# A fused conv-attention, Nystrom attention and MoE kernel: the pseudoinverse by squares of R alone, its factors applied to W

### Which function is being tuned?

```python
kernel_1 = softmax(q @ k_l^T)      # 1024 x 128, for each sample and head
kernel_2 = softmax(q_l @ k_l^T)    # A: 128 x 128
kernel_3 = softmax(q_l @ k^T)      # 128 x 1024
Ak = A^T / (n1 * ninf)
for _ in range(6):
    Ak = Ak @ (2 I - A @ Ak)
attn = kernel_1 @ (Ak @ (kernel_3 @ v))
```

### What does the change do?

X is no longer formed. TensorE squares R alone (128 columns for each head), and the five squares are kept in tiles of their own. The six factors (I + R^(2^k)) are applied to W instead, for a team of four heads at a time: four products of W of a head (32 columns) with the power of R fill four column groups of one 128 x 128 result, which VectorE copies out (`factor_out`), TensorE transposes (`factor_turned`), and VectorE adds to W (`factor_added`). Team 0 takes its six steps in slots 5 to 7, two in each. Team 1 takes its six steps after slot 8, one after the other; halves of the query projections and halves of the first transposes and scores of kernel_1 stand between them. A then multiplies the finished W.

```diff
-        RX = part(6, 2).rearrange("p (g h r m) -> p g h r m", g=NG, h=GH, r=2)
+        by_head = lambda ap: ap.rearrange("p (g h m) -> p g h m", g=NG, h=GH)
+        A_sb = by_head(part(6))
+        later_powers = sb("later_powers", [P, PINV_ITERS - 2, HEADS * M])
+        R_pow = [by_head(part(7)), by_head(part(23))] + [by_head(later_powers[:, k, :]) for k in range(PINV_ITERS - 2)]
...
-        pieces = [(p, g, None) for p in ("scores", "transpose") for g in range(NG)]
-        pieces += [(p, None, None) for p in ("norm 1", "norm inf", "spread")]
-        pieces += [("start", g, None) for g in range(NG)]
-        pieces += [(k, g, pair) for k in range(PINV_ITERS - 1) for g in range(NG) for pair in range(2)]
-        pieces += [(PINV_ITERS - 1, g, None) for g in range(NG)]
+        pieces = [(p, g) for p in ("scores", "transpose") for g in range(NG)]
+        pieces += [(p, None) for p in ("norm 1", "norm inf", "spread")]
+        pieces += [("start", g) for g in range(NG)]
+        pieces += [(k, g) for k in range(PINV_ITERS - 1) for g in range(NG)]
         n_pieces = len(pieces)
-        POWERS = pieces.index((0, 0, 0))
+        POWERS = pieces.index((0, 0))
         slot_pieces = {0: pieces[2:6], 1: pieces[6:POWERS]}
-        slot_pieces.update({h: pieces[POWERS + 4 * (h - 2):POWERS + 4 * (h - 1)] for h in range(2, NT)})
-        assert n_pieces == POWERS + 4 * (NT - 3) + NG
-
-        PIECE_BANK = {n + 1: (7, 1)[n] if n < NG else (1, 6)[n % 2] if n < POWERS else (7, 6, 1)[(n - POWERS) % 3]
+        slot_pieces.update({k + 2: pieces[POWERS + NG * k:POWERS + NG * (k + 1)] for k in range(PINV_ITERS - 1)})
+
+        PIECE_BANK = {n + 1: (7, 1)[n] if n < NG else (1, 6)[n % 2] if n < POWERS else (7, 6)[(n - POWERS) % 2]
                       for n in range(n_pieces)}
-        PIECE_BANK.update({n_pieces - 1: 1, n_pieces: 1})
+
+        TEAM = GH
+        TEAMS = HEADS // TEAM
+        TEAM_BANK = (1, 0)
+        FACTOR_OPS = 2 * PINV_ITERS
+        team_factors = {s: (2 * (s - 5), 2 * (s - 5) + 1) for s in range(5, NT)}
 
...
+                def query_part(k, c):
+
+                    g, half = k % NG, k // NG
+                    if c == 0 and k == 0:
+                        pe.wait_ge(pinv_in, i * NG + 2)
+                    elif c == 0 and k == 2:
+                        pe.wait_ge(factor_read, i * TEAMS * FACTOR_OPS + FACTOR_OPS)
+                    elif c == 0:
+                        pe.wait_ge(q_ready, i * 4 + k)
+                    mm = pe.matmul(PS[:, Q_BANK[k], :], wT_qkv[:, c, g * P:(g + 1) * P], xT[:, c, half * 512:half * 512 + 512],
+                                   start=c == 0, stop=c == KC - 1)
+                    if c == KC - 1:
+                        mm.then_inc(q_mm, 1)
+
                 def queries(k):
-
-                    g, half = k % NG, k // NG
-                    if k == 0:
-                        pe.wait_ge(pinv_in, i * NG + 2)
-                    elif k == 2:
-                        pe.wait_ge(pinv_ev, (i + 1) * n_pieces)
-                    else:
-                        pe.wait_ge(q_ready, i * 4 + k)
-                    project(Q_BANK[k], [wT_qkv[:, c, g * P:(g + 1) * P] for c in range(KC)], P, half, xT).then_inc(q_mm, 1)
+                    for c in range(KC):
+                        query_part(k, c)
...
-                    elif p < PINV_ITERS - 1:
-
-                        for h in (2 * pair, 2 * pair + 1):
-                            o = (h % 2) * 2 * M
-                            mm = pe.matmul(bank[:, o:o + 2 * M], RX[:, g, h, 0, :], RX[:, g, h].rearrange("p r m -> p (r m)"),
-                                           start=True, stop=True)
                     else:
+
                         for h in range(GH):
-                            mm = pe.matmul(bank[:, h * M:(h + 1) * M], RX[:, g, h, 0, :], RX[:, g, h, 1, :], start=True, stop=True)
+                            mm = pe.matmul(bank[:, h * M:(h + 1) * M], R_pow[p][:, g, h, :], R_pow[p][:, g, h, :], start=True, stop=True)
                     mm.then_inc(pinv_mm, 1)
 
+                def factor(q, k):
+
+                    before = (i * TEAMS + q) * FACTOR_OPS + 2 * k
+                    if k == 0:
+                        pe.wait_ge(pr_used, i * UNITS + NT + TEAM * (q + 1))
+                    else:
+                        pe.wait_ge(factor_read, before)
+                    pe.wait_ge(pinv_ev, i * n_pieces + (piece_no[(k - 1, NG - 1)] if k else POWERS))
+                    for j in range(TEAM):
+                        n = PLACE[TEAM * q + j]
+                        mm = pe.matmul(PS[HD * j:HD * j + HD, TEAM_BANK[q], 0:M], W_sb[:, TEAM * q + j, :],
+                                       R_pow[k][:, n // GH, n % GH, :], start=True, stop=True, tile_position=(0, HD * j))
+                    mm.then_inc(factor_mm, 1)
+
+                def factor_turned(q, k):
+
+                    pe.wait_ge(factor_read, (i * TEAMS + q) * FACTOR_OPS + 2 * k + 1)
+                    pe.transpose(PS[:, TEAM_BANK[q], P:2 * P], Z_turned, ident[:]).then_inc(factor_mm, 1)
 
                 for s in range(NT + 1):
                     mine = slot_pieces.get(s, [])
@@ -1124,50 +1151,82 @@
                     for k in range(2):
                         if s < NT:
                             turn_probs(NT + s, k)
+                    if s in team_factors:
+                        factor(0, team_factors[s][0])
                     if s == NT - 1:
                         pe.wait_ge(q_ready, i * 4 + 2)
                     for k in range(2):
                         if s < NT:
 
                             scores(NT + s + 1, k)
+                    if s in team_factors:
+                        factor_turned(0, team_factors[s][0])
                     if s == 1:
                         bulk_done(15)
+                    if s == NT:
+                        for k in range(2):
+                            scores(2 * NT + 1, k)
+                        factor_turned(0, PINV_ITERS - 1)
                     if 1 <= s <= NT:
                         values(NT + s - 1)
-                    if s == NT - 1:
-                        for k in range(2):
-                            scores(2 * NT + 1, k)
-                    if s == NT:
-                        inverse_piece(*pieces[-1])
+                    if s in team_factors:
+                        factor(0, team_factors[s][1])
                     if s == 0:
                         queries(0)
-                    for piece in mine[0:2] if s < NT - 1 else mine[0:1]:
-                        inverse_piece(*piece)
+                        for piece in mine[0:2]:
+                            inverse_piece(*piece)
+                    else:
+                        for piece in mine[0:1]:
+                            inverse_piece(*piece)
                     if s == 1:
                         queries(1)
-                    for piece in mine[2:]:
+                    if s in team_factors and s < NT - 1:
+                        factor_turned(0, team_factors[s][1])
+                    for piece in mine[2 if s == 0 else 1:]:
                         inverse_piece(*piece)
 
...
                 def head_values(hs):
-                    pe.wait_ge(pr_used, i * UNITS + NT + hs[-1] + 1)
+                    pe.wait_ge(factor_read, (i + 1) * TEAMS * FACTOR_OPS)
                     for h in hs:
                         n = PLACE[h]
-                        mm = pe.matmul(PS[:, 0, n * HD:(n + 1) * HD], RX[:, n // GH, n % GH, 1, :], W_sb[:, h, :],
+                        mm = pe.matmul(PS[:, 0, n * HD:(n + 1) * HD], A_sb[:, n // GH, n % GH, :], W_sb[:, h, :],
                                        start=True, stop=True)
                     return mm
 
                 finish(2 * NT - 1)
-                queries(2)
+                turn_probs(2 * NT, 0)
+                factor(1, 0)
+                query_part(2, 0)
+                factor_turned(1, 0)
+                turn_probs(2 * NT, 1)
+                factor(1, 1)
+                query_part(2, 1)
+                factor_turned(1, 1)
+                scores(2 * NT + 2, 0)
+                factor(1, 2)
+                scores(2 * NT + 2, 1)
+                factor_turned(1, 2)
+                query_part(3, 0)
+                factor(1, 3)
+                turn_probs(2 * NT + 1, 0)
+                factor_turned(1, 3)
+                query_part(3, 1)
+                factor(1, 4)
+                turn_probs(2 * NT + 1, 1)
+                factor_turned(1, 4)
+                factor(1, 5)
+                scores(2 * NT + 3, 0)
+                factor_turned(1, 5)
                 head_values(range(HEADS)).then_inc(y_head_mm, 1)
+                scores(2 * NT + 3, 1)
                 for s in range(NT + 2):
-                    if s < NT:
+                    if 2 <= s < NT:
                         for k in range(2):
                             turn_probs(2 * NT + s, k)
                     for k in range(2):
```

(96 more changed lines are left out.)

### Where does the old version spend its time?

How to read it: one execution, slowest core, us unless ns; L and a number is a source line. 1 busy time by engine, 2 the same in 40 slices (tenths; PEclk the granted TensorE clock), 3 DMA queues, 4 the chain that set the end, 5 groups by cost and what they waited for, 6 DMA issues and landing times.

```text
span 932.1 us, 21048 instructions
## 1 busy us (share of the span) xinstructions
PE 876.8 (94%) x6733; PEld 682.5 (73%) x6734; DVE 535.2 (57%) x1553; ACT 446.6 (48%) x1013; POOL 366.7 (39%) x457
## 2 busy tenths in 40 slices
PE   7999989999999999999999998889999999999994
PEld 5566767565767666676756676678999999999983
DVE  4677748687756688674878785654652222222221
ACT  3624377633349553347672435935444444444430
POOL 3340003161223143222313222355776666676764
PEclk9999999999999999999999999989999999999998
DMA  4100000300000210000142005296544443333330
GB/s 125 47 1 1 1 2 35 103 1 1 1 1 2 83 54 1 2 1 2 35 148 91 2 1 173 73 337 153 74 79 68 70 66 63 57 66 59 59 55 3
DMA packets 49771, 51.23 MB, mean 55 GB/s; under 512 B 12832, under 2 KB 42912, under 8 KB 49696
## 3 DMA queue, kind: packets, MB, share of 16 engines
q0 software_dynamic: 16768, 19.01, 12.8%
q1 hardware_dynamic: 30608, 31.11, 10.4%
q10 hardware_dynamic: 2320, 0.14, 0.2%
HBM read 33.13 MB, written 19.06 MB: 56 GB/s over the span
## 4 chain that ended last, share of the span: by engine, by line
PE 72%; DVE 11%; issue 5%; DMA 5%; ACT 3%; POOL 2%; SPq 1%; ACTq 0%; POOLq 0%; DVEq 0%
PE PS L729 12%; PE PS L1212 12%; PE PS L1223 11%; PE PS L1112 8%; PE PS L766 6%; DVE neg_max L1480 3%; PE PS L845 3%; PE PS L917 3%; PE PS L839 3%; PE PS L938 3%; PE PS L834 3%; DMA out_dram<-low,row_of 2%; PE PS L1037 1%; DMA low<-rows_scratch,token_of 1%; PE PS L922 1%
## 5 line engine op out<-in xcount | busy, mean ns | idle before, releaser
L1480 DVE TENSOR_REDUCE neg_max<-PS 128x1 f32<-128x1024 f32 (+1 forms) x96 | 117.4, 1223 | 76.2 <-PE PS L845 34.3
L1212 PE MATMUL PS<-low 128*128 128x128 f32 x1264 | 155.4, 277 | 0.0
L2103 DVE TENSOR_SCALAR low<-PS,slot_gate 128x256 f32<-128x256 f32 x79 | 38.2, 484 | 196.2 <-PE PS L1223 121.8
L1223 PE MATMUL PS<-arena,low 128*128 x632 | 149.3, 379 | 0.0
L1212 PEld LDWEIGHTS PS<-low 128*128 128x128 f32 x1264 | 149.0, 193 | 0.2
L729 PE MATMUL PS<-ident,arena 128*128 128x128 f32 x1008 | 132.4, 275 | 11.5 <-ACT arena L1340 9.1
L729 PEld LDWEIGHTS PS<-ident,arena 128*128 128x128 f32 x1008 | 114.5, 143 | 32.9 <-issue 23.6
L1340 ACT COPY arena<-PS 128x1024 f32<-128x1024 f32 x96 | 98.4, 1025 | 82.8 <-PE PS L729 82.8
L1223 PEld LDWEIGHTS PS<-arena,low 128*128 128x128 f32 x632 | 114.1, 190 | 12.3
L1418 ACT ACTIVATE low<-PS 128x512 f32<-128x512 f32 x79 | 47.2, 597 | 155.8 <-PE PS L1212 155.7
L1327 ACT ACTIVATE arena<-PS,neg_max 128x1024 f32<-128x1024 f32 x64 | 71.4, 1115 | 71.8 <-DVE neg_max L1480 70.4
(11 more groups left out here) (280 smaller groups left out, 1371.6 us busy)
## 6 DMA issues: line engine op xcount, KB each, us to landing
arena<-in_L_ffn_W_dram SPq DMA_DIRECT2D x32, 512.0 KB, 6.8
out_dram<-t SPq DMA_DIRECT2D x4, 1024.0 KB, 9.2
arena<-in_x_dram SPq DMA_DIRECT2D x3, 1024.0 KB, 6.5
rows_scratch<-arena SPq DMA_DIRECT2D x4, 512.0 KB, 3.3
rows_scratch<-arena SPq DMA_DIRECT2D x8, 256.0 KB, 2.6
low<-rows_scratch,token_of POOLq DMA_INDIRECT x79, 2.9
out_dram<-low,row_of POOLq DMA_INDIRECT x79, 3.8
arena<-in_x_dram SPq DMA_DIRECT2D x2, 512.0 KB, 5.0
```

Of the source, the lines that this page charges most:

```text
L1212: mm = pe.matmul(PS[:, 2 + p, hc * P:(hc + 1) * P], w1_now[:, p, c * H + hc * P:c * H + (hc + 1) * P], xgT[:, p, c, :], start=c == 0, stop ...
L1223: mm = pe.matmul(PS[:, 6 + p, 0:D], hT[:, p, c, :], w2_sb[:, bass.ds(e * (HC * D) + c * D, D)], start=c == 0, stop=c == HC - 1)
L1480: dve.tensor_reduce(dst, src, AX.X, ALU.max, negate=True).then_inc(s_max, 1)
```

### How fast was the old version?

| | us |
|---|---|
| median of 3 runs (lowest, highest) | 935.43 (933.68, 936.04) |
| profiled execution, its span | 933.86, 932.1 |
| TensorE busy | 876.8 (94% of the span) |
| VectorE, ScalarE, GpSimd busy | 535.2, 446.6, 366.7 |
| products of R with [R, X], TensorE busy | 74.4, 320 instructions |
| one sample's slots 2 to 6 of kernel_3 (83.45 to 115.10), TensorE busy | 31.65 of 31.65 |

### Faster or slower?

New time over old: 1.0078, so slower.

The changed kernel took 941.39 us (median of 5 runs, 939.14 to 943.55) against 933.82 us for the kernel before (933.01 to 936.04). The ratio is 1.0078, with a 95% interval of 1.0067 to 1.0090. The forecast was 918.5 us.

The account below looks back on a forecast made before the run. TensorE was taken to bound the kernel where the change acts; 5.6 us a sample shed, 0.8 us given back, net 4.8 us, 19 us for four, less 2 us, gives 918.5 us (8 in 10: 911 to 927 us).

Parts of the forecast that it names:

- Slots 2 to 6 of kernel_3 shed 5.6 us a sample: Five slots of kernel_3 save about 5.6 us a sample: 1.45 each in 2 to 4, 0.6 each in 5 and 6.
- The stretch from slot 7 to the third unit of kernel_1 takes 21.5 us: Behind the slots, products with X go (2.0 us), eight factor steps come (3.6 us): 21.5 us, 0.8 us more.
- TensorE works through it at one speed: Tacit in the forecast: from slot 7 on, TensorE's work and idle time were summed with no term for a slower clock.
- 2 us taken off for the routing's scatters, in the last sample: Last sample: 2 us off the saving, as scatters running beside the slots may not keep up.
- The way to the other side, an uncovered chain at 36 us: Rival: team 1's chain not covered, 1.5 us more per step, 36 us on top, kernel near 954 us; slower: 0.06.

### Why was the prediction wrong?

It said faster, 918.5 us, and the kernel became slower, 941.39 us against 933.82 us. The main cause is that the change's own saving, 2.5 us in each of three samples, was outweighed by two costs that the prediction's sum did not hold. The larger is a stop in the second sample, in which the trace has no update of a semaphore by any engine or DMA for 5.7 us: it costs 8.9 us. With seven of GpSimd's scatters of the routing moved out of the shortened slots of that sample, and nothing else changed, the kernel took 935.82 us (6.8 us less by the ratios), and its trace, of an execution of 933.74 us, has no stop. The other is TensorE's clock, which falls to half behind the chain of the second four heads: it costs 2.3, 2.3 and 1.0 us in the first three samples. With three waits of TensorE at the end of the chain filled by dummy transposes the kernel took 931.94 us, though only in part by the clock, as the stop got 4.7 us shorter in that run as well and the fourth sample 4.1 us longer. With both changes together it took 928.34 us, faster than the kernel before by 0.7%.

By the traces the sum is 932.1 - 7.5 (three samples at 2.5) + 8.9 (the stop) + 5.6 (the clock) - 0.4 (the fourth sample) + 0.9 (ahead of the samples and behind them) = 939.6 us, the span of the changed kernel. The two costs do not explain the whole miss. Without them the kernel is still some 10 us above the 918.5 us of the prediction; most of that comes from a stretch that was counted too short, and from the fourth sample.

- **Slots 2 to 6 of kernel_3 shed 5.6 us a sample: right in the total, by two misses that cancel.** The five slots took 25.96 us after and 31.65 us before, 5.69 us less. Slots 2 to 4 shed 1.6 us each (forecast: 1.45), as they took 4.7 us, and slots 5 and 6, with the first four heads' factors, 0.3 and 0.5 us (forecast: 0.6 each). The prediction let the sequence of transposes, scores, maxima and exponential hold a slot at about 4.75 us; its own rows put the end of the exponential at 106.98 - 102.44 = 4.54 us. In the changed kernel TensorE is busy for 25.90 of the 25.96 us, so its own work still sets these slots.
- **The stretch from slot 7 to the third unit of kernel_1 takes 21.5 us: mis-sized, and the step that failed even at full clock.** With the waits filled it ran at a clock of 1.00 from 108.26 to 132.53 us, 24.3 us. The chain of the second four heads took 12.4 us, from the first transposes of kernel_1 to the product for Y (115.68 to 128.08), 7.4 us went by before it, with waits of 0.90 and 0.41 us, and 4.5 us behind it. The prediction priced each factor step at 0.45 us. With the six steps of the chain left out a sample is 3.8 us shorter, 0.63 us a step with its waits, so these six cost 1.1 us more than the 2.7 us of the sum; where the other 1.7 us went isn't separated. At full clock a sample gained 2.5 us (102.8 to 100.3 us) and not 4.8 us. What stands between the landmark projections and slot 2, which the sum left out, gave 0.8 us of it.
- **TensorE works through it at one speed: the step that turned the sign, together with the stop.** Every price was read at a granted clock of 1.00. Behind the chain the clock was at 0.50 for 6.8, 6.8, 3.4 and 6.8 us in the four samples. The prediction counted TensorE's idle time in this stretch as a cost of its own size only. Before the change 3.16 us of idle time among dense projections left the clock alone; after it 2.83 us of idle time, with the six thin factor products (32 columns of weights), did not. The Trainium skill, in "TensorE: Matmul & The Clock Gate", section "A second HAM failure mode: psum-queue depth-cycling", tells of a kernel whose TensorE idles briefly and often between groups of matmuls, so that the clock swings between its two levels. This case's trace agrees: the longest wait at the end of the chain is 0.61 us, and filling 1.4 us of such waits kept the clock at 1.00 behind the chain of each of the four samples.
- **2 us taken off for the routing's scatters, in the last sample: the right kind of danger, at the wrong place and too small.** The stop that went away with half of them moved cost 8.9 us in the second sample: the maxima that stood ready at 237.8 us began at 242.10 us, TensorE halted inside a group of squares, and the clock was at half for 10.2 us behind it. In the trace no semaphore update is recorded from 236.37 to 242.06 us. The last sample paid its price only once the clock had been kept up: then TensorE waited 3.1 us for GpSimd, whose gather waited for the scatters to land, and that sample took 113.8 us; with the scatters moved as well it took 111.9 us, against 110.1 us before the change.
- **The way to the other side, an uncovered chain at 36 us: it didn't happen.** The interleaved halves of projections, transposes and scores do cover the chain, but for two waits of 0.38 us in each sample. The time did end on the other side, by mechanisms that were not named.

### What carries over to other kernels?

Where a change replaces dense matmuls by a chain of thin ones with short waits, price it at both levels of TensorE's clock, and look for the granted clock behind the chain as well as inside it; a few dummy transposes in waits that are there anyway can cost nothing (with eleven of them in a sample the clock stayed up, the first sample became 2.4 us shorter, and the product behind six of them started at 128.06 us as against 128.08 us). When a slot gets shorter, list everything that is paced by it, GpSimd's DMAs above all: here scatters that came every 3.2 us before came every 2.4 us, and a stop appeared. Compare sample by sample when the same code repeats; that showed at once that one sample of four was 8.7 us longer, more than the loss of the whole kernel, and that a run whose median met its forecast had done so by two effects that nobody had forecast.

### What was not expected of the hardware?

- Idle time in total didn't tell where the clock falls. With the second four heads' factors left out, waits of 1.28 and 0.61 us, 7 us apart around Y, left it at 1.00; with the factors in and waits of 0.38, 0.38 and 0.61 us within 6 us it fell to 0.50. Whether the thin products or the closeness of the waits made the difference is open.
- While the scatters of the second sample were under way, no semaphore update was recorded for 5.7 us in the changed kernel, and for 3.6 to 4.1 us in three kernels with other TensorE code (235.20 to 238.75, 243.82 to 247.93, 244.08 to 248.09 us); in two kernels with half of those scatters moved away no stop was seen. Why only the second sample has it, when the third and fourth issue scatters as closely, is open, as is what exactly is blocked. In all four kernels a 16 KB packet of the queue that the trace calls instruction ran within 0.9 us of the stop's start, so the fetching of instructions may have a part. Some updates are missing from the traces: by the kernel there are 768 for the landings of the scatters, and the traces with a stop hold 732 to 752 of them, those without one 756 to 767. VectorE's idle time of 5.38 us and TensorE's halt inside a group are there whatever was recorded of the updates. The Trainium skill, in "DMA: Bandwidth & Descriptors", section "Specifications", says that a DMA below 512 bytes does a read-modify-write. The scatter's packets are of 4 and 32 bytes in the trace; whether such writes make the stop no run here shows.
